# Prologue and first block of a two-branch transformer kernel rewritten: loads in quarters in the order of need, all weight residues on VectorE, gates turned into columns and later modulation spread over the phases

## The chip, the cores and the metric

The kernel runs on one core of one Trainium2 chip. The metric is the device time of one launch in microseconds (us), the median of several runs. The kernel before takes 2714.03 us (median of 3 runs, 2713.08 to 2714.76). PE is TensorE, DVE is VectorE, ACT is ScalarE, POOL is GpSimd, and SP is the queue that issues every DMA here.

## The reference, cut to what matters

x has 2 sequences of 4096 tokens and 512 features. Two branches follow one another, each behind a layer norm that is modulated by a row computed from a small condition vector c.

```python
mod = (silu(c) @ wmod).reshape(2, 6, 1, -1)          # c is 2 x 512, wmod is 512 x 3072
sa, ca, ga, sb, cb, gb = (mod[:, q] for q in range(6))
ga = (2 * (ga >= 0) - 1) * maximum(abs(ga), 0.25)     # gb in the same way
h = layernorm(x) * (1 + ca) + sa
# attention branch, on h: each of six inputs is a mixture of a token and the one before it
lin = lambda mix, W: (h + (prev - h) * mix) @ W.T
r, g, alpha = sigmoid(lin(x_r, W_r)), sigmoid(lin(x_g, W_g)), sigmoid(lin(x_a, W_a))
decay, k, v = exp(-softplus(lin(x_w, W_w))), tanh(lin(x_k, W_k)), lin(x_v, W_v)
state[t] = state[t-1] * decay[t] + (alpha * k * v)[t]
m = group_norm(r * state, groups of 32) * gn_w + gn_b
x = x + ga * ((m * g) @ W_out.T + b_out)
# feed-forward branch
h = layernorm(x) * (1 + cb) + sb
x = x + gb * (relu(h @ W1 + b1) @ W2 + b2)
```

## The kernel before, in words

The 8192 tokens are cut into 16 blocks of 512. The attention branch runs over all blocks, writes its raw output to DRAM, and the feed-forward branch then runs over all blocks. Five instruction streams, one for each engine, are written by hand and tied by semaphores; the order of the code is the order of execution on each engine.

Every product of fp32 numbers is made of three matmuls in a rounded fp32 format: high times high, high times residue, residue times high (`split_product`, lines 63 to 65). A weight therefore has to be split before use: the high part is a cast of the raw weight (`weight_hi`, L142, on ACT) and the residue is raw minus high (`weight_lo`, L148). The six projections stand in the order w, k, a, v, r, g and are called phases m = 0 to 5; W_out is number 6. In the kernel before, POOL makes the residues of weights 0, 1, 3, 5 and 6, and DVE those of 2 and 4.

In the attention branch a block has 24 pieces (6 phases of 4 chunks of 128 features). For piece n, ACT scales the previous token (`scale_prev`, L629), DVE adds the scaled current token (`mix_piece`, L936), ACT takes the high part (`hi_piece`, L637; its target and that of L941 lie in the weight tiles, and the profile names them w_hi and w_lo), and DVE takes the residue (`lo_piece`, L941). PE then runs 12 matmuls of 128x512 on the piece (`project`). A block has 6 x 48 = 288 such matmuls; from block 1 on another 48 stand between phases 4 and 5, the output projection of the block before (the rows whose inputs are y_hi and y_lo).

The rest of a block belongs to DVE and ACT: ACT drains PSUM through sigmoid or tanh (L667), DVE multiplies, scans over time, transposes and does the group norm. The layer norm of block i+1 is done while block i runs. Its rows are transposed by DVE in 32x32 squares (`turn_rows`) and put together by 16 DMAs (`exchange_rows`, L414), and ACT applies the modulation (`modulated`, L696) to get hT. DVE may not write the tile `turned` for block i (L986) before the exchange of block i+1 has landed, since both use that tile.

The prologue: SP loads c, two 1 MB parts of wmod (scale and shift), constants, x of block 0, and the weights. PE makes the two modulation rows (2x512, L155), ACT copies them out of PSUM, PE turns them into columns (L164), DVE writes them to `modulation` (L175). DVE normalizes x of block 0, PE transposes it (L558), ACT modulates it.

In block 0, PE also makes the gate row of the attention branch (`gate_rows`, L182) after phase 1, the two rows for the feed-forward modulation after phase 2, turns them after phase 4, and makes the feed-forward gate row there. `gate_out` (L191 to L202) works on a gate as two rows of 512 on 2 partitions in six dependent DVE steps, and the gate rows are stored to DRAM, to be broadcast later. The stores stand on SP's queue ahead of the exchange of rows for block 1.

## Time and profile before

| quantity | value |
|---|---|
| median of the runs | 2714.03 us (3 runs) |
| the profiled execution's own time | 2714.11 us |
| its span, from first to last instruction | 2712.3 us |
| PE busy | 2656.2 us (98%), 11600 instructions |
| DVE busy | 1819.8 us (67%), 2961 instructions |
| ACT busy | 1118.9 us (41%), 1828 instructions |
| POOL busy | 716.2 us (26%), 514 instructions |
| mean granted TensorE clock | 0.990 |

The profiled execution is 0.08 us from the median, so a sum made against it can be carried over as it stands; 1.8 us of its time lie outside the span. A busy share is a mean over very different stretches. The page's second part cuts the span in 40 slices of 68 us: in the first two PE is busy 7 tenths and 9 tenths, with a granted clock of 8 tenths, and in all others but the last it is busy 9 tenths or more (the highest digit) at a clock of 9 tenths or more. Waits that matter are therefore to be looked for in the first two slices.

### The profile page before, as it was taken

The page shows a single profiled execution, that of the slowest core. Times are in us where ns is not written, and L with a number is a line of the kernel's source. Part 1 is how long each engine was busy: PE and PEld are TensorE (multiplying, and loading weights), DVE is VectorE, ACT ScalarE, POOL GpSimd, SP SyncE. Part 2 cuts the span into 40 slices and gives each one's busy share as a digit, 9 for nine tenths or more (in the row PEclk, how much of TensorE's full clock was granted, in tenths as well). Part 3 has the DMA queues.
Part 4 walks back from the last instruction along what each step waited for, and adds up shares of the span by engine and source line. Part 5 has one row for each costly group of instructions (what it writes and reads, how often), then busy time and mean ns, then how long its engine had stood idle before and what let it go on. Part 6 is the DMA issues. An engine that isn't in the chain of part 4 may idle for free.

```text
span 2712.3 us, 35267 instructions
## 1 busy us (share of the span) xinstructions
PE 2656.2 (98%) x11600; PEld 2176.6 (80%) x11600; DVE 1819.8 (67%) x2961; ACT 1118.9 (41%) x1828; POOL 716.2 (26%) x514
## 2 busy tenths in 40 slices
PE   7799999999999999999999999999999999999998
PEld 5478888888888888887778888888888888888887
DVE  7699999999999999999654454445445454445541
ACT  5376776677777776676411111111111111111111
POOL 2032222221122222220422222222222232222222
PEclk8899999999999999999999999999999999999999
DMA  6111111111111111124311212022111212022110
GB/s 234 31 24 39 45 35 45 46 46 46 32 38 39 46 34 43 47 61 115 122 40 39 62 46 62 15 62 56 52 45 33 62 46 62 15 62 58 50 31 16
DMA packets 317807, 141.33 MB, mean 52 GB/s; under 512 B 265160, under 2 KB 265288, under 8 KB 317776
## 3 DMA queue, kind: packets, MB, share of 16 engines
q1 hardware_dynamic: 317776, 140.93, 19.6%
q8 instruction: 18, 0.29, 0.0%
q14 instruction: 13, 0.11, 0.0%
HBM read 74.82 MB, written 33.57 MB: 40 GB/s over the span
## 4 chain that ended last, share of the span: by engine, by line
PE 92%; DVE 4%; SPq 1%; issue 1%; ACT 1%; DMA 0%; POOL 0%; ACTq 0%; DVEq 0%
PE ps L63 30%; PE ps L65 30%; PE ps L64 30%; SPq L414 1%; PE ps L155 1%; DVE w_lo L941 0%; SPq L1455 0%; DVE mixed_in L936 0%; DVE w_lo L148 0%; ACT w_hi L142 0%; ACT w_hi L637 0%; DMA wmod_y<-in_wmod 0%; DVE g_sig L1023 0%; DVE turned L986 0%; DVE g_sum L996 0%
## 5 line engine op out<-in xcount | busy, mean ns | idle before, releaser
L1674 POOL TENSOR_TENSOR hid_lo<-hid,hid_hi 128x512 fp32r<-128x512 f32 x256 | 377.9, 1476 | 972.4 <-DVE hid_hi L1621 972.4
L63 PE MATMUL ps<-w_hi 128*128 128x512 f32 x1536 | 603.1, 393 | 31.1 <-DVE w_lo L941 16.1
L1540 ACT ACTIVATE hid<-ps,b 128x512 f32<-128x512 f32 x256 | 176.2, 688 | 1036.7 <-PE ps L65 1036.6
L64 PE MATMUL ps<-w_lo,w_hi 128*128 128x512 f32 x1536 | 601.0, 391 | 0.0
L65 PE MATMUL ps<-w_hi,w_lo 128*128 128x512 f32 x1536 | 600.7, 391 | 0.0
L1621 DVE CAST hid_hi<-hid 128x512 fp32r<-128x512 f32 x256 | 109.3, 427 | 723.9 <-PE ps L65 599.3
L63 PE MATMUL ps<-w_hi,hid_hi 128*128 128x512 f32 x1024 | 399.2, 390 | 2.4 <-POOL hid_lo L1674 2.4
L63 PE MATMUL ps<-h_hi,w_hi 128*128 128x512 f32 x1024 | 398.9, 390 | 2.6 <-DVE h_lo L1151 1.3
L64 PE MATMUL ps<-w_lo,hid_hi 128*128 128x512 f32 x1024 | 399.0, 390 | 0.0
L65 PE MATMUL ps<-w_hi,hid_lo 128*128 128x512 f32 x1024 | 398.8, 389 | 0.0
L65 PE MATMUL ps<-h_hi,w_lo 128*128 128x512 f32 x1024 | 398.4, 389 | 0.0
L64 PE MATMUL ps<-h_lo,w_hi 128*128 128x512 f32 x1024 | 398.4, 389 | 0.0
L63 PEld LDWEIGHTS ps<-w_hi 128*128 128x128 f32 x1536 | 290.4, 189 | 98.5 <-issue 22.0
L637 ACT ACTIVATE w_hi<-mixed_in 128x512 fp32r<-128x512 f32 x384 | 242.2, 631 | 300.7 <-PE ps L65 269.6
L65 PEld LDWEIGHTS ps<-w_hi,w_lo 128*128 128x128 f32 x1536 | 290.4, 189 | 60.8
L64 PEld LDWEIGHTS ps<-w_lo,w_hi 128*128 128x128 f32 x1536 | 290.7, 189 | 60.0
L941 DVE TENSOR_TENSOR w_lo<-mixed_in,w_hi 128x512 fp32r<-128x512 f32 x384 | 273.4, 712 | 66.1 <-ACT w_hi L637 65.3
L936 DVE SCALAR_TENSOR_TENSOR mixed_in<-hT,unmix,mixed_in 128x512 f32<-128x512 f32 x384 | 293.4, 764 | 1.7 <-ACT mixed_in L629 1.6
L629 ACT ACTIVATE mixed_in<-hT,mix 128x512 f32<-128x512 f32 x384 | 273.9, 714 | 6.2 <-DVE w_lo L941 6.1
L1294 POOL TENSOR_TENSOR g_var<-g_sum,share 128x16 f32<-128x16 f32 x64 | 32.7, 511 | 825.8 <-DVE g_sum L1007 825.8
L63 PEld LDWEIGHTS ps<-h_hi,w_hi 128*128 128x128 f32 x1024 | 192.4, 188 | 44.4 <-DVE h_lo L1151 2.3
L63 PEld LDWEIGHTS ps<-w_hi,hid_hi 128*128 128x128 f32 x1024 | 192.5, 188 | 42.6 <-POOL hid_lo L1674 2.8
(111 smaller groups left out, 3369.2 us busy)
## 6 DMA issues: line engine op xcount, KB each, us to landing
x2t<-in_x SPq DMA_DIRECT2D x32, 1024.0 KB, 5.4
o<-o_stage SPq DMA_DIRECT2D x64, 256.0 KB, 2.0
x2t<-turned SPq DMA_DIRECT2D x240, 64.0 KB, 2.3
xn<-o SPq DMA_DIRECT2D x15, 1024.0 KB, 6.2
xn<-hT SPq DMA_DIRECT2D x240, 64.0 KB, 2.3
out<-x2t SPq DMA_DIRECT2D x15, 1024.0 KB, 8.1
w_raw<-in_W SPq DMA_DIRECT2D x8, 1024.0 KB, 6.8
wmod_y<-in_wmod SPq DMA_DIRECT2D x4, 1024.0 KB, 10.0
```

The lines of the kernel that those rows point to most:

```text
L63: pe.matmul(acc, a_hi, b_hi, start=first, stop=False)
L64: pe.matmul(acc, a_hi, b_lo, start=False, stop=False)
L65: return pe.matmul(acc, a_lo, b_hi, start=False, stop=last)
L155: last = pe.matmul(rows, silu[:, k, :], wmod_group[:, k, :], start=k == 0, stop=k == KC - 1)
L629: act.activation(mixed_in[:, n % F32_RING], hT[:, c, 0:TOK], ACT.Copy, scale=mix[:, n:n + 1]).then_inc(prev_scaled, 1)
L637: act.activation(in_hi[:, n % HI_RING], mixed_in[:, n % F32_RING], ACT.Copy)\
L936: dve.scalar_tensor_tensor(made, hT[:, c, 1:1 + TOK], unmix[:, n:n + 1], made, ALU.mult, ALU.add).then_inc(mix_ready, 1)
L941: dve.tensor_tensor(in_lo[:, n % HI_RING], mixed_in[:, n % F32_RING], in_hi[:, n % HI_RING].bitcast(F32), ALU.subtract)\
L1294: pool.tensor_tensor(g_var[:, c, :], g_sum[:, c, :], share[:], ALU.mult)\
L1540: act.activation(hid[:, j % 2], up_bank[j % 2], ACT.Relu, bias=b1[:, j:j + 1])\
L1621: dve.tensor_copy(hid_hi[:, j % 2], hid[:, j % 2]).then_inc(hid_hi_set, 1)
L1674: pool.tensor_tensor(hid_lo[:, j % 2], hid[:, j % 2], hid_hi[:, j % 2].bitcast(F32), ALU.subtract).then_inc(hid_lo_set, 1)
```

## The change

The two parts of wmod that block 0 needs are loaded as four quarters of the contraction (each with both parts), x of block 0 as four groups of 128 tokens between them, and the weight of phase 0 as four quarters; most constants move behind the weight of phase 1. PE takes the modulation quarter by quarter. The shift row leaves PSUM on DVE, the scale row on ACT. The transposes of x go to four banks of their own. All weight residues are made by DVE. Each of the four later rows (attention gate, feed-forward scale, shift, gate) is made by PE behind a phase of its own (0 to 3), copied by ACT, and turned into columns by PE behind the next. The gates are then computed on 128x8 elements and stored to DRAM column by column, two DMAs for each row of DRAM. The body of block 0 is written out apart (`first_body`) on PE, ACT and DVE. The bodies of the other blocks keep their order.

```diff
-def gate_out(dve, gate, raw, bias, rows, step, before):
+def gate_columns(dve, gate, raw, columns, step, before):
...
-        load_wmod("scale", 1)
-        load_wmod("shift", 0)
-        loads = [(ident, identity), (mix, mixes), (gn_wb, gn), (keep, keep_in), (b1, b1_in)]
-        load_x(0)
-        load_weight(0)
+        def store_gate(row, slot):
+            part = gate_cols[:, slot].rearrange("p (c b) -> p c b", b=batches)
+            for b in range(batches):
+                sp.dma_start(gate_views[row][:, :, b], part[:, :, b], allow_slow_non_contiguous=True)\
+                  .then_inc(gates_out, 16)
...
+        for k in range(2):
+            load_wmod_part(k)
+        for s in range(SUB):
+            sp.dma_start(xt[:, s], x_view[s]).then_inc(x0_in[s] if s < SUB - 1 else x_in, 16)
+        for k in range(2, KC):
+            load_wmod_part(k)
...
-        sp.wait_ge(gate_step, 2 * GATE_STEPS)
-        sp.dma_start(gate_views[2], gate).then_inc(gates_out, 16)
+        store_gate(0, 0)
+        sp.wait_ge(biased, 1)
+        store_gate(1, 1)
         exchange_rows(1)
```

On PE, block 0, with `later_rows(m)` the row of a phase and `turn_later(m - 1)` its turning:

```diff
+        def first_body():
+            for m in range(NP):
+                for k in range(KC):
+                    project(0, m, k)
+                if m == 0:
+                    pe.wait_ge(h_ready, KC)
+                if 1 <= m < NP - 1:
+                    turn_later(m - 1)
+                if m < NP - 2:
+                    later_rows(m)
```

On ACT, the prologue:

```diff
+        for c in range(KC + 1):
+            if c < KC:
+                modulated(0, (c,))
+            if c > 0:
+                hi_piece(0, c - 1)
+            scale_prev(0, c)
```

On DVE, the prologue:

```diff
+        for k in range(KC):
+            dve.wait_ge(w0_in[k], 16)
+            dve.tensor_copy(w_hi[:, 0, k], w_raw[:, 0, k]).then_inc(early_hi_set, 1)
+            weight_lo(dve, early_hi_set, k + 1, w_raw[:, 0, k], w_hi[:, 0, k], w_lo[:, 0, k],
+                      w_ready[0])
+            mix_piece(0, k)
+            lo_piece(0, k)
+        split_lo(1)
```

On POOL, behind `layer_norm_rstd(0)`:

```diff
-        for k in range(KC):
-            weight_lo(pool, w0_hi_set, k + 1, w_raw[:, 0, k], w_hi[:, 0, k], w_lo[:, 0, k],
-                      w_ready[0])
-        split_lo(1)
-        body(0, False, True)
+        layer_norm_rstd(1)
```

The queue of SP at the program's start, in the kernel before (wmod_y takes the scale and the shift part, g_sig the gate part, w_raw the raw weights, x2t the rows of x):

```order
L422 DMA cT<-in_cT 128x8
L390 DMA wmod_y<-in_wmod 128x4x512 x2
L427 DMA ident<-in_identity 128x128
L427 DMA mix<-in_mix 128x24
L427 DMA gn_wb<-in_gn 128x8
L427 DMA keep<-in_keep 128x17
L427 DMA b<-in_b 128x16
L400 DMA x2t<-in_x 128x4x512
L394 DMA w_raw<-in_W_w 128x4x512
L394 DMA w_raw<-in_W_k 128x4x512
```

The same place on the same queue in the changed kernel:

```order
L432 DMA cT<-in_cT 128x8
L422 DMA wmod_y<-in_wmod 128x2x512 x2
L436 DMA x2t<-in_x 128x512 x4
L422 DMA wmod_y<-in_wmod 128x2x512 x2
L439 DMA ident<-in_identity 128x128
L440 DMA mix<-in_mix 128x24
L442 DMA w_raw<-in_W_w 128x512 x4
L393 DMA w_raw<-in_W_k 128x4x512
```

The same bytes are asked for up to the weight of phase 1, less three small constants; x stands between the halves of the modulation.

DVE from the layer norm of block 0 to the first residues of a piece, in the kernel before:

```order
L175 TENSOR_SCALAR modulation<-ps 128x4 x4
L903 TENSOR_SCALAR keep_now<-keep 128x1
L906 TENSOR_SCALAR current<-modulation 128x8
L921 TENSOR_SCALAR x2t<-x2t,less_mean,rstd 128x512 x4
L1140 CAST w_hi<-w_raw 128x512 x4
L936 SCALAR_TENSOR_TENSOR mixed_in<-hT,unmix,mixed_in 128x512 x2
L941 TENSOR_TENSOR w_lo<-mixed_in,w_hi 128x512
L936 SCALAR_TENSOR_TENSOR mixed_in<-hT,unmix,mixed_in 128x512
L941 TENSOR_TENSOR w_lo<-mixed_in,w_hi 128x512
```

The same place on DVE in the changed kernel:

```order
L995 TENSOR_SCALAR x2t<-x2t,less_mean,rstd 128x512 x4
L945 COPY rows_sb<-ps 2x512
L1241 TENSOR_SCALAR unmix<-mix 128x24
L171 TENSOR_SCALAR modulation<-ps 128x4 x4
L980 TENSOR_SCALAR current<-modulation 128x8
L1247 CAST w_hi<-w_raw 128x512
L148 TENSOR_TENSOR w_lo<-w_raw,w_hi 128x512
L1010 SCALAR_TENSOR_TENSOR mixed_in<-hT,unmix,mixed_in 128x512
L1015 TENSOR_TENSOR w_lo<-mixed_in,w_hi 128x512
```

The layer norm now stands ahead of the modulation, and each quarter of the first weight is cast and subtracted by DVE just before the piece that meets it.

DVE behind phase 3 of block 0 in the kernel before, from the last product with v to the first scan:

```order
L959 TENSOR_TENSOR x2t<-x2t,ps 128x512 x2
L175 TENSOR_SCALAR modulation<-ps 128x4 x4
L191 COPY o_stage<-ps 2x512
L193 SCALAR_TENSOR_TENSOR o_stage<-o_stage 2x512
L195 TENSOR_SCALAR o_stage<-o_stage 2x512
L198 SCALAR_TENSOR_TENSOR o_stage<-o_stage 2x512
L200 SCALAR_TENSOR_TENSOR o_stage<-o_stage 2x512
L202 TENSOR_TENSOR o_stage<-bias,o_stage 2x512
L936 SCALAR_TENSOR_TENSOR mixed_in<-hT,unmix,mixed_in 128x512
L941 TENSOR_TENSOR w_lo<-mixed_in,w_hi 128x512
L967 SCALAR_TENSOR_TENSOR x2t<-decay,state,x2t 128x512
```

The same place on DVE in the changed kernel:

```order
L1033 TENSOR_TENSOR x2t<-x2t,ps 128x512 x2
L148 TENSOR_TENSOR w_lo<-w_raw,w_hi 128x2048
L1010 SCALAR_TENSOR_TENSOR mixed_in<-hT,unmix,mixed_in 128x512
L1015 TENSOR_TENSOR w_lo<-mixed_in,w_hi 128x512
L1041 SCALAR_TENSOR_TENSOR x2t<-decay,state,x2t 128x512
```

The columns of the modulation and the feed-forward gate have left this place for the end of block 0; the residue of W_out stands in it.

## Rows read from the trace of the kernel before

**Rows 1.** The page's fourth part: shares of the chain that ended last, by engine.

```profile
PE 92%; DVE 4%; SPq 1%; issue 1%; ACT 1%; DMA 0%; POOL 0%; ACTq 0%; DVEq 0%
```

**Rows 2.** PE's waits, 0 to 330 us (total, times, longest in us).

```profile
PE ps L63 <- DVE w_lo L941: 16.1, 3, 11.9
PE ps L63 <- issue: 5.4, 1, 5.4
```

**Rows 3.** Busy us (instructions) of each engine by window, granted clock, DMA share, GB/s.

```profile
100.00:120.00 20.00, 14.05 (x51) 9.98 (x48) 12.91 (x20) 5.92 (x11) 0.00 (x0) 0.83 0.34 54
120.00:140.00 20.00, 7.33 (x16) 5.29 (x17) 19.22 (x30) 12.45 (x21) 0.00 (x0) 0.60 0.16 52
180.00:200.00 20.00, 20.00 (x90) 16.37 (x89) 19.62 (x31) 11.36 (x21) 0.00 (x0) 1.00 0.30 54
```

**Rows 4.** Timeline of PE: first matmul of the output projection in blocks 1, 2.

```profile
194.48 0.39 PE L63 MATMUL ps<-w_hi,y_hi 128*128 128x512 f32 x1
...
270.64 0.39 PE L63 MATMUL ps<-w_hi,y_hi 128*128 128x512 f32 x1
```

**Rows 5.** Timeline of the prologue (start us, us, engine, line, operation, idle before).

```profile
6.66 9.44 PE L155 MATMUL ps<-wmod_y,silu 128*2 128x512 f32 x16 [6.66 <-DMA wmod_y<-in_wmod]
...
12.46 2.48 DVE L910 BATCH_NORM_STATS2 stats<-x2t 128x6 f32<-128x512 f32 x4 [1.85 <-DMA x2t<-in_x]
...
15.91 1.02 POOL L1285 TENSOR_TENSOR rstd<-var_eps,half 128x4 f32<-128x4 f32 x1 [14.90 <-DVE var_eps L80]
...
18.07 1.91 DVE L921 TENSOR_SCALAR x2t<-x2t,less_mean,rstd 128x512 f32<-128x512 f32 x4
...
21.33 0.78 ACT L696 ACTIVATE hT<-ps,current 128x512 f32<-128x512 f32 x1 [4.61 <-PE ps L558]
...
27.71 0.77 PE L63 MATMUL ps<-w_hi 128*128 128x512 f32 x1 [3.01 <-DVE w_lo L941]
```

**Rows 6.** The DMA view, 0 to 100 us in 40 slices.

```profile
GB/s 10 301 403 332 396 389 385 388 386 387 49 360 333 401 390 388 388 231 9 0 0 0 3 224 199 0 0 7 0 0 0 0 0 0 0 0 0 0 0 0
```

**Rows 7.** Timeline at the residue of weight 1, and a free residue.

```profile
28.64 4.57 POOL L148 TENSOR_TENSOR w_lo<-w_raw,w_hi 128x2048 fp32r<-128x2048 f32 x1 [1.61 <-ACT w_hi L142]
...
29.11 4.64 DVE L941 TENSOR_TENSOR w_lo<-mixed_in,w_hi 128x512 fp32r<-128x512 f32 x1 [0.88 <-ACT w_hi L637]
...
34.33 0.68 DVE L941 TENSOR_TENSOR w_lo<-mixed_in,w_hi 128x512 fp32r<-128x512 f32 x1
```

**Rows 8.** Instructions on the raw weights (count: ns min/median/max, first and last start).

```profile
L142 ACT ACTIVATE w_hi<-w_raw x14: 1894/1908/1931, 26.7 to 1348.0; 128x2048 fp32r<-128x2048 f32 x14
L148 DVE TENSOR_TENSOR w_lo<-w_raw,w_hi x10: 2249/2280/2289, 45.1 to 1357.2; 128x2048 fp32r<-128x2048 f32 x10
```

**Rows 9.** Timeline at the end of block 0.

```profile
100.98 0.68 DVE L191 COPY o_stage<-ps 2x512 f32<-2x512 f32 x1 [3.21 <-issue]
...
105.26 11.67 SPq L414 DMA_DIRECT2D x2t<-turned  x16
...
118.69 1.52 ACT L696 ACTIVATE hT<-x2t,current 128x512 f32<-128x512 f32 x2 [7.04 <-DMA x2t<-turned]
...
131.67 0.79 PE L63 MATMUL ps<-w_hi 128*128 128x512 f32 x1 [11.88 <-DVE w_lo L941]
```

**Rows 10.** The chain of waits, a gate row (start us, us, what).

```profile
53.20 3.52 PE ps L182 x8
```

**Rows 11.** The page's sixth part: the exchange (count, KB each, us to landing).

```profile
x2t<-turned SPq DMA_DIRECT2D x240, 64.0 KB, 2.3
```

**Rows 12.** The page's fifth part: the four steps of a piece (busy, mean ns, idle before).

```profile
L637 ACT ACTIVATE w_hi<-mixed_in 128x512 fp32r<-128x512 f32 x384 | 242.2, 631 | 300.7 <-PE ps L65 269.6
...
L941 DVE TENSOR_TENSOR w_lo<-mixed_in,w_hi 128x512 fp32r<-128x512 f32 x384 | 273.4, 712 | 66.1 <-ACT w_hi L637 65.3
L936 DVE SCALAR_TENSOR_TENSOR mixed_in<-hT,unmix,mixed_in 128x512 f32<-128x512 f32 x384 | 293.4, 764 | 1.7 <-ACT mixed_in L629 1.6
L629 ACT ACTIVATE mixed_in<-hT,mix 128x512 f32<-128x512 f32 x384 | 273.9, 714 | 6.2 <-DVE w_lo L941 6.1
```

More of the change, by code:

```diff
@@ L200, in gate_out @@
     dve.scalar_tensor_tensor(gate, raw, 2.0, gate, ALU.mult, ALU.subtract).then_inc(step, 1)
-    dve.wait_ge(step, before + 5)
-    dve.tensor_tensor(raw, bias, gate, ALU.mult).then_inc(step, 1)
 def attention(nc, ctx, x, o_out, gate_dram, mixes, w_proj, w_out, b_out, gn, cT_in, wmod, w1_view,
@@ L1081, in body @@
                 piece(i, 16 + c)
-                if before and c < KC - 1:
+            use_v(i, 2)
+            use_v(i, 3)
+            split_lo(NP)
+            for c in range(KC):
+                piece(i, 20 + c)
+                scan(i, c)
+            for c in range(KC):
+                use_r(i, c)
+                turn(i, c, EXCHANGE)
+                if c == 1:
+                    mix_piece(1, 0)
+                elif c > 1:
+                    piece(1, c - 2)
+                if c > 0:
+                    group_sum(i, c - 1)
+            group_center(i, 0)
+            group_sum(i, 3)
+            group_center(i, 1)
+            group_variance(i, 0)
+            group_center(i, 2)
+            group_variance(i, 1)
+            piece(1, 2)
+            group_center(i, 3)
+            piece(1, 3)
+            group_variance(i, 2)
+            take_later(1)
+            take_later(2)
+            feed_forward_gate()
+        def body(i):
+            j = i - 1
+            dve.wait_ge(x_in, 16 * (i + 2))
+            piece(i, 4)
+            group_variance(j, 3)
+            layer_norm_stats(i + 1, 0)
+            piece(i, 5)
+            layer_norm_stats(i + 1, 1)
+            layer_norm_stats(i + 1, 2)
+            piece(i, 6)
+            group_scale(j, 0)
+            layer_norm_stats(i + 1, 3)
+            piece(i, 7)
+            layer_norm_moments(i + 1)
+            set_current(i + 1)
+            for c in range(KC):
+                piece(i, 8 + c)
+                turn_back(j, c)
+                if c < KC - 1:
+                    group_scale(j, c + 1)
+                else:
+                    gate_y(j, 0)
+            for c in range(KC):
+                piece(i, 12 + c)
+                if c < KC - 1:
+                    gate_y(j, c + 1)
+                turn_rows(i + 1, c)
+            for c in range(KC):
+                if c == KC - 1:
+                    use_v(i, 0)
+                use_a(i, c)
+                if c == KC - 1:
+                    use_v(i, 1)
+                piece(i, 16 + c)
+                if c < KC - 1:
                     y_lo_chunk(j, c)
@@ L1301, in group_rstd, with body @@
                 .then_inc(g_rstd_set, 1)
[L1303 to L1316 removed]
+        def body(i):
+            for c in range(KC):
+                group_rstd(i - 1, c)
+            layer_norm_rstd(i + 1)
         pool.memset(share[:], 1.0 / GROUP).then_inc(const_set, 1)
```

465 lines of the change are left out of this document (230 added, 235 removed).

## The prediction, as put on record before the changed kernel ran

> **What bounds the kernel now.** I read the chain that ended last, then PE's waits, then busy time by windows, then the timeline of the first 200 us. The chain lies on PE for 92% of the span [rows 1], so a microsecond is worth something only where PE stands or runs at the low clock. Nearly all of that is early: PE waits 16.1 us for residues of pieces and 5.4 us once more in the first 330 us [rows 2]; between 100 and 140 us it is busy 21.4 us of 40, at a granted clock of 0.83 and 0.60, while from 180 us on it is busy all the time at 1.00 [rows 3].
>
> The steady part gives PE's price. The output projections of blocks 1 and 2 start at 194.48 and 270.64 us [rows 4], so a block takes 76.16 us, and each of its 336 matmuls 0.2267 us. From the start of block 1 to its output projection stand 240 matmuls, 54.4 us. If PE had not lost anything there, block 1 would have begun at 194.5 - 54.4 = 140.1 us. I call this its effective start; what the change moves it by, it moves the end by, as the order behind it is kept. Block 0 itself has 288 matmuls, 65.3 us. So some 75 us of the first 140 are other things: 27.7 us before the first piece [rows 5], four rows of gates and modulation at 3.5 us each [rows 10], waits and the low clock.
>
> **Part 1, the prologue.** The first three rates of 2.5 us slices sum to 1.8 MB by 7.5 us, then 2.6 MB by 10, 3.6 by 12.5 and 4.6 by 15 us [rows 6]. Before, 1.05 MB (passed at 5.7 us) released PE at 6.66, and x (3.2 MB with all ahead of it, passed at 11.6) released DVE at 12.46 [rows 5]: a load is seen 0.9 us after its bytes are through. With the new order the first modulation quarter (0.52 MB) is there at 5.1 us, the second at 6.6, the last of x (2.1 MB) at 9.4, the modulation's last two at 10.9 and 12.2, the quarters of the first weight at 13.0 to 15.1. Sixteen passes took 9.44 us [rows 5] and would take 7.04 at the pace of eight in 3.52 [rows 10]; the excess of 2.4 us is the low clock, 5.5 passes at double length. Begun at 5.1 with no quarter late, PE ends at 14.5.
> The x side is not last: statistics of the last group by 10.1, 1.0 us of small steps and 1.0 of POOL [rows 5] to 12.1, the layer norm's 1.9 to 14.0. From the end of the modulation to `current` I take 1.9 us (copy 0.7 on DVE, turning 0.3, columns and current 0.6, handovers 0.3): 16.4 us, against an hT that began at 21.33 before. Then hT 0.8, scaling 0.7, mix 0.7, high part 0.6, residue 0.7 [rows 5, 12]: the first piece's matmul at 20.0 instead of 27.71. That is a gain of 7.7 us, of which 2 to 3 come from POOL no longer being in DVE's way and from ACT no longer doing hT of three more chunks first. Bounds: 17.5 us, if handovers cost nothing and the low clock does not recur, and 27.7, as before. I take 20.0, as each term but the handovers has a row.
> The next three pieces need per piece on DVE a cast 0.4, residues 0.6 and 0.6, mix 0.7 and one wait for ACT 0.6, 2.9 us in all; PE takes 12 x 0.2267 = 2.7 us each, and the first 4.8 at the low clock, so PE is not kept waiting. Phase 0 ends at 20.0 + 10.9 + 2.0 (ten matmuls at the low clock) = 32.9.
>
> **Part 2, residues on DVE.** A residue on POOL took 4.57 us, and the piece residue on DVE that began 0.5 us later lasted 4.64 us instead of 0.68 [rows 7]: POOL's operation stops DVE's. The same work on DVE takes 2.28 us [rows 8]. So four whole weights on POOL cost DVE about 4 x 4.0 us of standing and now cost 4 x 2.28, and the quarters of weight 0 add 4 x 0.6 for a similar stall saved. DVE gets lighter by some 7 us, not heavier. I checked the one that is tight: the residue of weight 1 follows ACT's cast of 1.9 us [rows 8], done at 30.9, and is ready at 33.2; piece 4 is ready at 35.3. PE does the attention gate's row (3.5 us) after phase 0 and comes at 36.4. Slack 1.1 us; without that row between, PE would wait 2.4.
> The others have more: by the same walk piece 8 is ready at 48.7 for 51.2, piece 12 at 60 for 66, piece 16 at 72 for 80.6. ACT waits for the raw weight 4 at about 45.6; it lands by 43, if the loads after 23.6 us go at the rate of before.
>
> **Part 3, rows and gates.** PE's work stays: four rows at 3.5 us. The turning is now 4 times 0.3 us. The wait of 3.2 us that ends in the row copy at 100.98 and the five steps after it, which held piece 20 and so PE for 5.4 us [rows 2, 9], are gone: the feed-forward gate stands behind everything in block 0, on 8 columns instead of 512. Cost there: nine small operations on 8 columns or fewer, an estimate of 1.5 us of DVE behind piece 3 of block 1, ahead of piece 5.
>
> **Part 4, the exchange for block 1.** Before, it was issued from 105.26 to 116.9 us behind the last gate store, ACT waited 7.0 us for it, and PE 11.9 us more [rows 9]. Now it waits only for `turned`, full at about 66.5 us, and for four gate stores. It is done at 66.5 + 11.7 + 2.3 [rows 9, 11] = 80.5 us, and is asked for at about 93: 12.5 us of cover. The stores write single elements of 4 bytes, which no row shows. Bounds: below, the issue share of an exchange DMA, 11.67/16 = 0.7 us; above, an issue plus landing each, 3.0 us [rows 9, 11]. Four of them after 56.5 us are done by 68.5 even then, 2 us into the cover. I take 0.7 and price zero.
>
> **Sum for block 0.** 20.0 + 65.3 (288 matmuls) + 2.0 (low clock) + 14.1 (rows) + 1.2 (turning) = 102.6 us for PE's arrival at block 1. What is late next is the join. Block 0 has no output projection between phases 4 and 5, so DVE has 10.9 us less to finish block 0 and prepare pieces 0 to 3 of block 1. By the walk, piece 0 is ready at 100.8 and piece 1 at 103.9, both in time, but the high part of piece 2 now stands on ACT behind the four sigmoids of phase 5 and two squares: 107.5, its residue at 109.3, for 108.2 on PE. One microsecond late: 103.7. I add 1.4 us for handovers that a walk misses, from the 0.2 to 0.4 us gaps between dependent steps in the same stretch of before. Effective start 105.1 instead of 140.1: 35.0 us less.
>
> The last block gets two element stores and a wait for them on SP, ahead of the loads of two broadcast rows that DVE adds between two pieces. The wait of one landing, 3 us by the exchange [rows 9, 11], I take as hidden, since these loads are issued before the last block starts and first used in its second phase, 10.9 us in; an estimate for stores of twice that is 0 to 2 us, and it stands in the range.
>
> The sum against the profiled execution: 2714.1 - 35.0 = 2679.1; its own time is 0.1 us above the median, so I forecast 2679.
>
> **Rivals.** *A, the join is the new bound.* DVE works 19.2 of 20 us in the join of before [rows 3] and the new one has the same work with no output phase. If each of its 15 or so dependent steps between the last r output and piece 2 takes 0.4 us more, PE loses 6 to 8 us more: 2686. For it: DVE's share. Against: the POOL stalls are gone. *B, the prologue gives nothing.* Quarters of 256 KB could stream slower than whole loads. If the rate fell from 390 to 200 GB/s, the modulation would end 5 us later, at 19.5 to 20, and the first piece at 25: 2684; with no gain at all 2687. Against: even at the exchange's pace of one DMA in 0.7 us [rows 9], quarters of 262 KB are asked for at 375 GB/s, nearly the rate of rows 6. *C, the element stores take over, slower than before.* If each of the four takes s us in turn, the exchange ends at 56.5 + 4s + 14 and costs 4s - 22.5 us once s passes 5.6; it eats the whole 35 us from s = 14.4, and with s = 18 gives 2729. For it, only that 512 elements go each alone; against it, that one exchange DMA also moves 512 runs (of 128 bytes) and takes 0.7 + 2.3 us [rows 9, 11]. *D, all handovers hide:* no late piece at the join, 2676.
>
> On C a page speaks against the change. The Trainium skill, "DMA: Bandwidth & Descriptors", section "Rules for kernel authors", says that a strided last dimension becomes one descriptor for each element and should be rearranged. By the rule alone no time follows for this store; no run here shows it yet. On B the same page, section "Measured (HBM→SBUF, 128 partitions, SWDGE, issued from GpSimd)", advises batches of 1 MiB or more; the quarters go against it, though there it speaks of single transfers, and the rows of this kernel are of loads that queue up.
>
> **How the numbers follow.** Forecast (2677 to 2682) 0.56; A 0.17; B 0.10; C 0.03; D and a little better 0.14. The range takes in the forecast, A, B and D down to 2674: 2674 to 2688, with under 2 in 10 outside. A change of 0.2% is 5.4 us, about what a measurement of this kernel can tell from none. Faster by more than that has all of the forecast, A, B and D, 0.97; slower has C's upper part, 0.02; 0.01 lies between.
>
> **What would show it.** First product matmul at 20.0 us (L63), phase 0's end near 33, no residue on POOL and no DVE piece step above 0.8 us in block 0, the exchange issued before 85 us and no ACT wait for it, no PE wait above 1.5 us between 33 and 100 us, and the output projection of block 1 at 159.5 us. A first piece after 23 us speaks for B; a PE wait above 4 us for a residue at 103 to 115 us for A; an exchange issued after 90 us for C. A shift of the output projection of block 1 that differs from the shift of the end would refute that all behind it is kept.

## The result, and the profile after

| quantity | before | after |
|---|---|---|
| median of the runs | 2714.4 us (2713.08 to 2715.16, 4 runs) | 2689.1 us (2687.76 to 2689.49, 4 runs) |
| ratio after to before | | 0.9907, 95% interval 0.9895 to 0.9919 |
| the profiled execution's own time | 2714.11 us | 2687.76 us |
| its span | 2712.3 us | 2685.7 us |
| mean granted TensorE clock | 0.990 | 0.997 |

The changed kernel is 25.3 us faster by the medians. The forecast was 35 us faster, 2679, with a range up to 2688: the sign and most of the size came true, and the time lies 1.1 us above the range. The profiled execution was the fastest of the four, 1.3 us below their median. Of the first and fourth part of the page after:

```profile
PE 2647.8 (99%) x11608; PEld 2170.1 (81%) x11608; DVE 1807.3 (67%) x2968; ACT 1119.4 (42%) x1829; POOL 688.5 (26%) x506
...
PE 92%; DVE 4%; DMA 1%; ACT 1%; SPq 1%; issue 1%; POOL 0%; ACTq 0%; DVEq 0%
```

PE's busy time fell by 8 us, although it ran eight instructions more: a matmul at the low clock counts as busy for longer, and there is less low clock now. The other 18 of the 26.6 us of span were waiting. PE's waits from 0 to 330 us, which answer to [rows 2] (total, times, longest):

```profile
PE ps L540 <- DMA wmod_y<-in_wmod: 5.7, 2, 5.1
PE ps L63 <- DVE w_lo L1015: 4.2, 2, 3.0
PE ps L63 <- ACT x2t L688: 2.2, 1, 2.2
PE ps L63 <- ACT decay L688: 1.7, 1, 1.7
```

The 16.1 us for residues have become 4.2 and the 5.4 are gone. Two waits for ACT's draining of PSUM remain. The one for decay is new. The one for x2t is not: the kernel before has it at the same place of block 1, and [rows 2] leave it out. On PE, before:

```profile
162.95 0.50 PE L63 MATMUL ps<-w_hi 128*128 128x512 f32 x1 [2.24 <-ACT x2t L667]
```

The timeline of PE after shows where its waits stand:

```profile
5.06 5.48 PE L540 MATMUL ps<-wmod_y,silu 128*2 128x512 f32 x8 [5.06 <-DMA wmod_y<-in_wmod]
...
20.44 0.47 PE L63 MATMUL ps<-w_hi 128*128 128x512 f32 x1 [3.05 <-DVE w_lo L1015]
...
32.72 3.60 PE L155 MATMUL ps<-g_sig,silu 128*2 128x512 f32 x8
...
110.54 0.50 PE L63 MATMUL ps<-w_hi 128*128 128x512 f32 x1 [1.16 <-DVE w_lo L1015]
...
119.35 0.50 PE L63 MATMUL ps<-w_hi 128*128 128x512 f32 x1 [1.71 <-ACT decay L688]
...
132.75 0.50 PE L63 MATMUL ps<-w_hi 128*128 128x512 f32 x1 [2.21 <-ACT x2t L688]
...
164.19 0.39 PE L63 MATMUL ps<-w_hi,y_hi 128*128 128x512 f32 x1
...
240.35 0.39 PE L63 MATMUL ps<-w_hi,y_hi 128*128 128x512 f32 x1
```

The first product is at 20.44 us where [rows 5] had 27.71, and from 33 us to the wait that ends at 110.54 PE waits for nothing. The last two rows answer to [rows 4]. A block still takes 76.16 us, and both output projections have come 30.29 us earlier. The span, however, is only 26.6 us shorter: 3.7 us are lost again between there and the end. Measured from the output projection of block 2, 2441.66 us followed before and 2445.35 follow now. So two things are to be explained, a gain of 30.3 instead of 35.0 at the start, and a loss of 3.7 that was priced at zero.

**The start of block 1.** From the matmul at 110.54, which is the first on piece 2, back over the 24 matmuls of pieces 0 and 1 (5.4 us) the effective start is 105.1 us, the predicted number. What came after it was not in the sum: the waits of 1.71 and 2.21 us, some 0.3 us for each restart, 4.5 us in all; 164.19 - 54.4 = 109.8 is 4.7 above 105.1. The kernel before has a loss there too. Its first matmul on piece 2 is at 142.42 us, which is an effective start of 137.0, while its output projection gives the 140.1 of the prediction: 3.1 us are lost behind piece 2, most of it in the wait of 2.24 us. So up to piece 2 the change gains 31.9 us, and behind it 1.6 us are lost again. The order of ACT and DVE behind the wait for x2t, after:

```profile
131.40 0.81 ACT L738 ACTIVATE square_normed<-square_normed,gn_wb 128x512 f32<-128x512 f32 x1 [0.77 <-DVE square_normed L1091]
132.12 1.06 ACT L688 ACTIVATE x2t<-ps 128x512 f32<-128x512 f32 x2
```

ACT drains phase 1 (132.12 us) only behind a step of the group norm of block 0, and that step waits for DVE; PE goes on at 132.75. DVE has no gap from 94 to 127 us. Windows of the kernel after, which answer to [rows 3]:

```profile
100.00:120.00 20.00, 17.13 (x75) 13.56 (x74) 19.68 (x40) 12.78 (x22) 11.42 (x10) 1.00 0.14 52
120.00:130.00 10.00, 10.00 (x46) 8.25 (x45) 9.59 (x22) 6.73 (x12) 5.62 (x5) 1.00 0.01 2
```

DVE is the third engine of a row: 19.68 of 20 us.

**The last block.** Timeline of SP, DVE and PE at its start, after:

```profile
1170.97 1.11 SPq L429 DMA_DIRECT2D f_gate_rows<-gate_cols  x2
1182.86 0.33 SPq L483 DMA_DIRECT2D rows_sb<-o_gate_rows  x1
...
1187.61 1.29 DVE L1273 TENSOR_TENSOR x2t<-x2t,rows_sb 128x512 f32<-128x512 f32 x2 [4.53 <-DMA rows_sb<-o_bias_rows]
...
1201.95 0.50 PE L63 MATMUL ps<-w_hi 128*128 128x512 f32 x1 [2.65 <-ACT x2t L688]
```

The broadcast rows are asked for 11.9 us after the element stores of the feed-forward gate, DVE stands 4.53 us for them, and PE then waits 2.65 us. The DMA view gives the time from issue to landing (the last number). For 1170.5 to 1184.5 us, in 40 slices of 0.35 us:

```profile
DMA  1999128999999970000000000000000000000000
...
rows_sb<-o_gate_rows SPq DMA_DIRECT2D x1, 256.0 KB, 4.0
...
f_gate_rows<-gate_cols SPq DMA_DIRECT2D x2, 2.0 KB, 10.5
```

The queues move nothing from 1175.8 us on, and SP, which waits for the stores' semaphore, goes on 7 us later (1182.86).

### The profile page after: what moved, and what is told of

It is laid out like the page before. It is cut to its first block, busy times and chain, and to the rows that moved or that the text cites. A ratio compares the mean times of both kernels' runs of the same rounds, so it can differ in the third digit from the quotient of the medians.

```text
span 2685.7 us, 35293 instructions
## 1 busy us (share of the span) xinstructions
PE 2647.8 (99%) x11608; PEld 2170.1 (81%) x11608; DVE 1807.3 (67%) x2968; ACT 1119.4 (42%) x1829; POOL 688.5 (26%) x506
## 4 chain that ended last, share of the span: by engine, by line
PE 92%; DVE 4%; DMA 1%; ACT 1%; SPq 1%; issue 1%; POOL 0%; ACTq 0%; DVEq 0%
PE ps L63 30%; PE ps L65 30%; PE ps L64 30%; DVE w_lo L1015 1%; PE ps L155 1%; DVE mixed_in L1010 0%; DMA f_gate_rows<-gate_cols 0%; SPq L413 0%; SPq L1553 0%; DVE w_lo L148 0%; ACT w_hi L658 0%; DMA wmod_y<-in_wmod 0%; ACT w_hi L142 0%; DVE square_normed L1091 0%; DVE g_sig L1097 0%
## 5 line engine op out<-in xcount | busy, mean ns | idle before, releaser
L1015 DVE TENSOR_TENSOR w_lo<-mixed_in,w_hi 128x512 fp32r<-128x512 f32 x384 | 264.3, 688 | 69.9 <-ACT w_hi L658 69.3
L1010 DVE SCALAR_TENSOR_TENSOR mixed_in<-hT,unmix,mixed_in 128x512 f32<-128x512 f32 x384 | 283.0, 737 | 0.8 <-ACT mixed_in L650 0.7
```

Source lines behind the costliest of these rows:

```text
L1010: dve.scalar_tensor_tensor(made, hT[:, c, 1:1 + TOK], unmix[:, n:n + 1], made, ALU.mult, ALU.add).then_inc(mix_ready, 1)
L1015: dve.tensor_tensor(in_lo[:, n % HI_RING], mixed_in[:, n % F32_RING], in_hi[:, n % HI_RING].bitcast(F32), ALU.subtract)\
```

## The experiments

What each is compared with stands in its table row: the median, the ratio to the kernel before, run alongside (with its 95% interval), the start of the output projection of block 1 in the profiled execution (after: 164.19), and what follows from the same matmul of block 2 to the end of the span (after: 2445.35). Most expectations number their theories; a number holds within its own expectation, and what it stands for is said there. Theory 1 of the first expectations and of two_rows_in_join, where it is about DVE's backlog, is theory 5 of the last heading.

| run | median us | ratio | output of block 1 | from block 2 to the end |
|---|---|---|---|---|
| after | 2689.1 | 0.9907 [0.9895, 0.9919] | 164.19 | 2445.35 |
| store_late | 2686.91 | 0.9898 [0.9882, 0.9915] | 167.10 | 2442.54 |
| rows_in_join | 2685.39 | 0.9898 [0.9881, 0.9914] | 161.37 | 2444.97 |
| both_late | 2683.16 | 0.9888 [0.9872, 0.9905] | 162.73 | 2442.61 |
| pool_back | 2690.99 | 0.9917 [0.9901, 0.9934] | 166.35 | 2445.69 |
| filler | 2689.2 | 0.9907 [0.9890, 0.9923] | 164.21 | 2447.3 |
| x_behind | 2693.75 | 0.9924 [0.9908, 0.9941] | 169.07 | 2447.1 |
| exchange_first | 2709.43 | 0.9984 [0.9974, 0.9993] | 189.98 | 2442.1 |
| two_rows_in_join | 2684.78 | 0.9893 [0.9876, 0.9909] | 162.23 | 2443.1 |
| steady_order_in_join | 2683.16 | 0.9888 [0.9871, 0.9904] | 162.28 | 2443.2 |
| both_late_late_tail | 2683.36 | 0.9888 [0.9872, 0.9905] | 162.93 | 2441.7 |
| steady_order_and_late_tail | 2681.5 | 0.9881 [0.9865, 0.9898] | 159.58 | 2443.3 |

The runs of one kernel spread over 0.8 to 4.6 us. So neither median differences under about 2 us nor a single start of block 1's output are read as effects below, unless a wait in the trace says the same. The 2441.66 us of the kernel before belong in the last column too.

### The element stores in the last block (store_late)

The same kernel, with the stores of the feed-forward gate behind the two broadcast loads, and the wait for them only ahead of the load that reads them:

```diff
         load_x(blocks, 0)
-        sp.wait_ge(gate_step, 2 * GATE_STEPS)
-        store_gate(2, 2)
-        sp.wait_ge(gates_out, 3 * 16 * batches)
+        sp.wait_ge(gates_out, 2 * 16 * batches)
         for q in range(2):
             sp.dma_start(rows_sb[:, q], gate_dram[q][:, 0:D].partition_broadcast(P))\
               .then_inc(first_in, 16)
+        sp.wait_ge(gate_step, 2 * GATE_STEPS)
+        store_gate(2, 2)
...
+        sp.wait_ge(gates_out, 3 * 16 * batches)
```

> The changed kernel, with the two element stores of the feed-forward gate row and the wait for them moved behind the loads of the two broadcast rows in the last block. Theory 1 (the stores' landing, 9.4 to 11.3 us, holds those loads, DVE waits 4.5 us and PE 2.65 us and what follows): DVE's wait of 4.5 us and PE's waits of 2.65 and 0.25 us in the last block go, the output projection of block 1 starts at 164.2 as in the changed kernel, and the time falls by 3.0 to 3.7 us. Rival (the PE wait in the last block comes from DVE's backlog after an earlier end, not from the stores): the waits stay and the time is within 0.5 us.

Timeline of SP and DVE of this kernel at the same place:

```profile
1173.89 0.55 SPq L481 DMA_DIRECT2D rows_sb<-o_gate_rows  x1
...
1174.95 1.30 SPq L429 DMA_DIRECT2D f_gate_rows<-gate_cols  x2
...
1185.91 1.29 DVE L1274 TENSOR_TENSOR x2t<-x2t,rows_sb 128x512 f32<-128x512 f32 x2
```

The load is issued half a microsecond behind that of x, DVE's row has no wait any more, and PE's 2.65 us wait in the last block is gone. From block 2 to the end it takes 2.8 us less. The last column of the table says the same over all kernels: the five with the stores ahead of the loads have 2445.0 to 2447.3 (mean 2446.1), the six with the stores behind 2441.7 to 2443.3 (mean 2442.7), and the two without element stores 2441.66 and 2442.1. So the landing costs 3.3 us, most of the 3.7; what is left over is within the spread of a group. The median gained 2.2 us, less than the 3.0 to 3.7 expected, and block 1's output was expected at 164.2 and came at 167.10. In the profiled execution the granted clock was 0.50 from 20 to 25 us and 0.88 from 25 to 30, which had made PE 1.3 us late by piece 2 of block 1, and 0.83 from 130 to 140, which added the other 1.6.

### The modulation rows in the join (rows_in_join, both_late)

rows_in_join puts the last row (the feed-forward gate's) behind phase 4 instead of phase 3, and turns it behind phase 5, so PE has 4 us of other work that much closer to block 1 while DVE prepares it. Both_late is this with store_late.

```diff
-                if 1 <= m < NP - 1:
+                if 1 <= m < NP - 2:
                     turn_later(m - 1)
-                if m < NP - 2:
+                if m < NP - 3:
                     later_rows(m)
+                elif m == NP - 2:
+                    later_rows(m - 1)
+                elif m == NP - 1:
+                    turn_later(m - 2)
...
```

(ACT's copy of the row moves with it.)

> The changed kernel, with the row of the feed-forward gate made by PE behind phase 4 instead of phase 3, and turned behind phase 5. PE's work is the same; 3.6 us of it stand where PE waits for DVE. Theory 1 (the three PE waits at 110 to 133 us, 5.1 us together, are DVE's backlog of block 0's tail): the backlog has 3.6 us longer, the waits shrink to 1.5 to 2 us and the time falls by 3 to 3.6 us. Rival (they are waits of the order on ACT, such as the drains of phases 0 and 1 behind pieces, which come at a fixed distance whatever DVE has in hand): the waits stay and the time is within 1 us.

> store_late and rows_in_join in one kernel. Both theories 1: the gains add, 6 to 7.3 us below the changed kernel, about 2682.5 us. If one of the rivals holds, only the other's part is there.

PE's waits of both_late, 0 to 330 us:

```profile
PE ps L541 <- DMA wmod_y<-in_wmod: 5.7, 2, 5.2
PE ps L63 <- DVE w_lo L1020: 3.0, 1, 3.0
PE ps L63 <- ACT x2t L693: 2.2, 1, 2.2
PE ps L63 <- ACT decay L693: 0.4, 1, 0.4
```

The residue wait of piece 2 (1.16) is gone and that for decay fell from 1.7 to 0.4; rows_in_join has the same numbers. The wait for x2t did not move, 2.2 us in all three kernels, as in the kernel before. The three waits fell from 5.1 to 2.7 us, not to the 1.5 to 2 expected: theory 1 holds for two of them, and for x2t the rival's sign came. The medians are 3.7 us below the changed kernel (3 to 3.6 expected) and 5.9 (6 to 7.3 expected). So the wait for x2t does not depend on PE's arrival alone; what sets it is looked for under theory 5.

### All residues on DVE (pool_back)

The residues of weights 3, 5 and 6 back on POOL; everything else as after.

```diff
-            split_lo(3)
...
-            split_lo(5)
...
-            split_lo(NP)
...
+        for m in (3, 5, NP):
+            weight_lo(pool, w_hi_set, m, w_raw[:, m], w_hi[:, m], w_lo[:, m], w_ready[m])
```

> The changed kernel, with the residues of weights 3, 5 and 6 given back to POOL. Theory 1 (a residue on POOL stops DVE for some 4.4 us, against 2.28 us of DVE's own work): three DVE operations of 4.5 to 5.2 us again. In the middle of block 0 DVE has slack, so the time rises by 0 to 3 us; a residue that falls into DVE's full stretch shows on PE. Rival (DVE's load is what counts, and POOL takes 6.8 us off it): the time falls by 1 us or more.

Timeline of POOL and DVE, then the windows of the whole core (POOL is the fifth engine) in this kernel:

```profile
47.13 4.51 POOL L148 TENSOR_TENSOR w_lo<-w_raw,w_hi 128x2048 fp32r<-128x2048 f32 x1
47.25 4.94 DVE L1015 TENSOR_TENSOR w_lo<-mixed_in,w_hi 128x512 fp32r<-128x512 f32 x1 [0.56 <-ACT w_hi L658]
...
59.62 4.63 POOL L148 TENSOR_TENSOR w_lo<-w_raw,w_hi 128x2048 fp32r<-128x2048 f32 x1 [7.98 <-ACT w_hi L142]
...
60.00:80.00 20.00, 20.00 (x86) 13.69 (x85) 19.20 (x17) 13.52 (x22) 8.97 (x2) 1.00 0.25 38
80.00:100.00 20.00, 20.00 (x83) 14.04 (x82) 19.79 (x31) 12.90 (x23) 0.00 (x0) 1.00 0.10 16
```

With three residues (6.8 us of work) taken from it, DVE is busy 56.02 us of the 60 between 40 and 100, against 53.47 in the kernel after. It executed 17 instructions from 60 to 80 and was busy 19.20 us. That is [rows 7] again: each of the three residues on POOL meets an operation of DVE, and these last 4.94, 4.00 and 5.10 us, until POOL is done. The Trainium skill, "SBUF — State Buffer", section "SBUF: two separate sides", calls the pair of ports that the two share an exclusive lock for the whole instruction, not a split of bandwidth; this trace agrees, as the DVE residue that began 0.12 us behind POOL's ended 0.55 us behind it. The kernel lost about 2 us (2690.99 against 2689.1). Block 1's output is 2.2 us later, and two waits of PE at 52.29 and 54.75 us, 0.73 and 0.83 us with their restarts, make most of it; the kernel after has no wait there. So this part of the change is a real, small gain.

### Theory 3, the clock behind the first wait (filler)

PE waits 3.05 us for the first piece. In the profiled executions of kernels that are the same up to there, the matmuls behind that wait run at the full clock in some (granted clock 1.00 from 20 to 25 us in after and both_late) and partly at the low one in others (0.70 in rows_in_join, 0.50 in store_late). Filler runs 20 transposes that nobody uses in that wait.

```diff
+            if c == KC - 1:
+                for n in range(20):
+                    pe.transpose(ps[:, 0, n % SUB * P:(n % SUB + 1) * P], xt[:, n % SUB, 0:P], ident[:])
```

> The changed kernel, with 20 extra transposes (of rows already in place, into a bank that phase 0 starts anew) between the transposes of chunks 2 and 3 of block 0: PE works through most of the 3.05 us in which it waits for the first piece. Theory 3 (whether phase 0 runs at the low clock differs from run to run, at 0 to 2.9 us, and this is where the runs of one kernel differ): phase 0 at a granted clock of 1.00, no more matmuls of 0.63 us there, the median falls by 1 to 2 us and the runs spread less. Rival (the extra transposes only delay chunk 3, and the spread comes from elsewhere): the time stays within 0.5 us, or rises.

In its profile the wait is 0.86 us and the clock 1.00 for all of block 0; block 1's output starts at 164.21, as in the profiled execution after. The median is 2689.2 against 2689.1. The gain of 1 to 2 us was not there, and the four runs spread over 1.6 us, as the 1.7 of the changed kernel. The profile can't say more, since that of the changed kernel had the clock at 1.00 without filler. Two things differ between the profiled executions by 1 to 3 us. One is the clock: from 20 to 30 us as said, and 0.83 instead of 1.00 from 130 to 140 us in store_late and both_late. The other is the way from block 2 to the end, which was 2 us longer in filler than in after, with no new wait. What sets these from one execution to the next is open.

### The order of the loads (x_behind)

x of block 0 behind all four modulation quarters, instead of between them:

```diff
-        for k in range(2):
+        for k in range(KC):
             load_wmod_part(k)
         for s in range(SUB):
             sp.dma_start(xt[:, s], x_view[s]).then_inc(x0_in[s] if s < SUB - 1 else x_in, 16)
-        for k in range(2, KC):
-            load_wmod_part(k)
```

> The changed kernel, with x of block 0 loaded behind all four modulation quarters instead of between them; the bytes are the same. Theory 5 (x and the modulation are both close to the bound at the start): the last of x is there at 12.2 us instead of 9.4, the layer norm ends at 16.8 and the first piece at 22 to 22.5 instead of 20.4, so the time rises by 1.5 to 2 us. Rival (the modulation alone sets the start, and its quarters now come earlier): the first piece comes at 20 us or before, no loss.

Timeline of PE in its prologue:

```profile
5.16 9.41 PE L538 MATMUL ps<-wmod_y,silu 128*2 128x512 f32 x16 [5.16 <-DMA wmod_y<-in_wmod]
16.70 1.00 PE L583 MATMUL ps<-ident,x2t 128*128 128x128 f32 x4 [2.14 <-DVE x2t L993]
23.15 0.77 PE L63 MATMUL ps<-w_hi 128*128 128x512 f32 x1 [1.75 <-DVE w_lo L1013]
```

PE's modulation is no sooner done, the transposes wait 2.14 us for the layer norm, and the first product is 2.7 us later, this time at the low clock (0.50 until 25 us). It costs 4.6 us, where 1.5 to 2 were expected. The place of x between the quarters is worth 2.7 us of that by itself; the rest came with the low clock behind it. Quarters of 256 KB and 512 KB did stream: the first modulation quarter released PE at 5.06, predicted 5.1.

### Theory 4, the exchange alone (exchange_first)

The kernel before, with one line moved: the exchange of rows for block 1 ahead of the last gate row's store.

```diff
+        exchange_rows(1)
         sp.wait_ge(gate_step, 2 * GATE_STEPS)
         sp.dma_start(gate_views[2], gate).then_inc(gates_out, 16)
-        exchange_rows(1)
```

> The kernel before, with the exchange of rows for block 1 issued ahead of the last gate store instead of behind it. Theory 4 (the exchange's lateness costs what DVE waited for it, 5.9 us, as DVE needs 12 us from there to the first residue of block 1): ACT's 7.0 and DVE's 5.9 us go, the first piece of block 1 comes at 125.8 instead of 131.7, and the time falls by 5.5 to 7 us, to about 2708. Rival (as the prediction had it, the exchange is the largest part of the gain; PE's wait of 11.9 us goes with it): the time falls by 10 us or more.

Timeline of SP and of PE there (the last nine of the sixteen DMAs; the first is issued at 69.86 us):

```profile
74.72 6.01 SPq L414 DMA_DIRECT2D x2t<-turned  x9
...
125.68 0.79 PE L63 MATMUL ps<-w_hi 128*128 128x512 f32 x1 [6.13 <-DVE w_lo L941]
```

PE's wait in [rows 9], 11.88 us, is 6.13, and piece 0 comes at 125.68, as expected. The time is 4.8 us less, a little under the 5.5 to 7 expected, as a wait of 0.66 us for decay has come in behind. The late exchange was a real wait and is worth some 5 us by itself; what then holds piece 0 of block 1 is DVE, behind the gate steps and the pieces of [rows 9].

### Theory 5, DVE is behind (two_rows_in_join, steady_order_in_join, and the two late tails)

All have the late stores; in the two late tails they come later still, at the end of the last block. Two_rows_in_join moves a second row of modulation into the join: the shift row behind phase 4, the gate row into phase 5 after its second chunk.

```diff
                     project(0, m, k)
+                    if m == NP - 1 and k == 1:
+                        turn_later(2)
+                        later_rows(3)
...
```

> The changed kernel with the late store of the last block (as store_late), and with two rows, feed-forward shift and gate, moved into the join: the shift row behind phase 4, the gate row in the middle of phase 5. PE's work is the same, and 7.2 us of it stand where DVE is behind. Theory 1 (the join's waits are DVE's backlog): the wait of 2.2 us for the drain of phase 1 and that of 0.4 us in both_late go too, so the time falls by 2 to 3 us below both_late, to 2680 to 2681. Rival (that wait comes from the order of block 1 itself, where the drain of phase 1 stands behind the group norm's scaling): it stays at 2.2 us and the time is that of both_late, 2683.

Its waits in block 1 stayed (decay 0.39, x2t 2.22), though PE had 4 us of other work more, and its median, 2684.78, is the rival's and not the 2680 to 2681 of its theory 1. The timelines of DVE and ACT show a reason:

```profile
105.38 0.69 DVE L1089 TENSOR_REDUCE g_sum<-square_normed 128x16 f32<-128x512 f32 x1 [2.27 <-ACT square_normed L742]
...
102.19 2.64 ACT L696 ACTIVATE g_sig<-ps 128x512 f32<-128x512 f32 x4 [3.08 <-PE ps L65]
104.72 1.14 ACT L742 ACTIVATE square_normed<-turned 128x512 f32<-128x512 f32 x2
```

ACT's squares stand behind its drain of phase 5, so DVE's sum over them waits for PE to finish phase 5. Work that PE is given there delays DVE as well. The later blocks have another order: squares first, then the drain in two halves. Steady_order_in_join writes this order into block 0, on ACT and on DVE:

```diff
             hi_piece(i + 1, 0)
             scale_prev(i + 1, 2)
+            group_square(i, 0)
+            group_square(i, 1)
             hi_piece(i + 1, 1)
             scale_prev(i + 1, 3)
             copy_rows(3)
-            out_of_psum(i, 5, range(KC))
-            group_square(i, 0)
-            group_square(i, 1)
             hi_piece(i + 1, 2)
             scale_prev(i + 1, 4)
+            out_of_psum(i, 5, (0, 1))
             hi_piece(i + 1, 3)
             scale_prev(i + 1, 5)
+            out_of_psum(i, 5, (2, 3))
             group_square(i, 2)
```

(on DVE pieces (1,0) and (1,1) move from between the turns to behind the centring of chunks 0 and 1.)

> two_rows_in_join with the order of the later blocks in the join of block 0: ACT squares chunks 0 and 1 before it drains phase 5, and DVE centres, sums and prepares pieces (1,0) and (1,1) in turn. Theory 5 (the wait for ACT's drain of phase 1 in block 1 comes from DVE running behind in the join, of which 2.27 us is a wait for a square that stands behind the drain of phase 5 on ACT): the 2.27 us wait of DVE goes, the matmul's wait for ACT's x2t at 130.8 (2.22 us) falls to under 0.5, output of block 1 starts at 160.5 or before (162.23 in two_rows_in_join), time 2682 to 2683. Rival (what paces block 1 there is DVE's own work, which has no gap, or the ring of pieces behind PE): the wait stays over 1.5 us and the time is 2684 to 2686; pieces (1,0) and (1,1) come later in this order, and a wait at the block's first matmul of 1 us or more would take it to 2686.

Steady_order_and_late_tail also takes four of the gate's five steps out of the join and makes them in the last block:

```diff
         def feed_forward_gate():
             dve.wait_ge(later_turned, len(LATER))
-            gate_columns(dve, gate_cols[:, 2], gate_cols[:, 3], later_columns[3], gate_step, GATE_STEPS)
+            dve.tensor_copy(gate_cols[:, 3], later_columns[3]).then_inc(gate_step, 1)
...
+            gate_tail(dve, gate_cols[:, 2], gate_cols[:, 3], gate_step, GATE_STEPS)
             part_lo(1, 0, w1_ready[0])
```

> steady_order_in_join and in addition the four short steps that make the feed-forward gate from its columns moved from the join into the end of the last block, with its stores; only the copy out of PSUM stays. Theory 5: DVE is 0.8 us further ahead (four steps, 0.17 us each and 0.2 from start to start); if a wait for x2t is left, it falls by up to 0.8 us, else nothing. Time 2681.5 to 2683, against 2682 to 2683 for steady_order_in_join. Rival: no change to steady_order_in_join, within 0.3 us.

And both_late_late_tail does only that, in the old order:

> both_late with the same four steps moved into the last block, and the order of the join left as it is. In both_late DVE has no gap from 92 to 124 us, so what is taken off its work must show: theory 5 expects the waits for decay (0.4 us) and x2t (2.2 us) to sum to 0.8 us less, output of block 1 at 161.9 instead of 162.73, and 2682.4 against both_late's 2683.16. Rival (ACT or the ring paces block 1): waits as before, 2683.2.

PE's waits, 0 to 330 us, first of steady_order_in_join:

```profile
PE ps L63 <- DVE w_lo L1024: 3.0, 1, 3.0
PE ps L63 <- ACT x2t L696: 1.4, 1, 1.4
```

of both_late_late_tail:

```profile
PE ps L63 <- DVE w_lo L1025: 3.0, 1, 3.0
PE ps L63 <- ACT x2t L698: 1.9, 1, 1.9
```

and of steady_order_and_late_tail:

```profile
PE ps L63 <- DVE w_lo L1029: 3.3, 3, 3.0
PE ps L63 <- ACT x2t L701: 0.3, 1, 0.3
```

with its window:

```profile
100.00:120.00 20.00, 20.00 (x91) 16.24 (x90) 19.13 (x42) 15.97 (x29) 17.00 (x13) 1.00 0.00 0
```

The two waits for ACT in block 1, decay and x2t, sum to 2.6 us in two_rows_in_join and 1.4 with the steady order, 2.7 in both_late and 1.9 with the late tail alone, and 0.3 with both. The late tail took 0.7 us off, about the 0.8 expected; the steady order 1.2, where over 1.7 was expected, since 0.7 us of DVE's wait for the square was left. Together they all but end the wait, and PE is busy all 20 us. Block 1's output starts at 159.58, next to the 159.5 that was predicted for the change itself, in an execution whose granted clock was 1.00 from 20 us on; steady_order_in_join, at 0.50 from 20 to 25 us and 0.89 from 25 to 30, has it at 162.28, where 160.5 was expected. The medians follow for the last version (2681.5) and for the steady order (2683.16, expected 2682 to 2683); that of both_late_late_tail (2683.36, expected 2682.4) did not come down from both_late's 2683.16; its executions spread over 4.6 us and 0.7 cannot be told in them. The verdict on theory 5 rests on the waits. That for x2t stayed at 2.2 us whatever PE was given to do meanwhile, and shrank with what was taken out of DVE's way. The late tail in the old order is the clean case, since it takes nothing but DVE steps out of the join; the steady order changes ACT and DVE together, and their shares are not told apart. So DVE was late in block 1, and the drains of ACT that stand behind DVE's results made PE wait.

Steady_order_and_late_tail beats both kernels: 2681.5 us, 32.4 below the kernel before run alongside (2713.94) and 7.6 below the median of the changed kernel.

## Why the prediction was right or wrong

- **The bound, the prologue and block 0: right within 1.1 us, in part by terms that cancel.** First product 20.44 (20.0 predicted), end of phase 0 at 32.72 (32.9): the low clock of 2.0 us that was put into it did not come in the profiled execution, but the pieces came 3.1 us apart, paced by DVE, and not 2.7; the residue of weight 1 done in time and no wait from 33 us to the end of block 0. Rows with their turning cost 4.1 us each from end to start instead of 3.8, and block 1 begins at 103.7 instead of 102.6: the last turning starts at 92.42 us, phase 5 behind it at 92.76, and its 48 matmuls take 10.9.
- **Residues on DVE: right.** None on POOL, and no DVE piece step above 0.8 us in block 0. pool_back gives the size, 2 us.
- **The exchange: right.** Issued at 64.67 us with 11.90 us for 16 DMAs, no ACT wait for it.
- **Up to piece 2 of block 1: the right number, by luck in part.** Effective start 105.1 in both. PE arrived 1.1 us later than predicted (103.7 for 102.6) and was held 1.4 us, not the 1.0 of the walk and the 1.4 for handovers.
- **The join, the step that failed first.** The walk ended with piece 2, and 1.4 us of handovers were to stand for all that it left out. It had two more places to visit: the drains of phases 0 and 1 of block 1, which stand on ACT behind work that follows DVE. They cost 4.5 us. The subtraction hid this. The 140.1 us of the kernel before are measured at its output projection and hold 3.1 us lost behind piece 2, among them the wait of 2.24 us at 162.95; the 105.1 us hold nothing of the kind. Taking one from the other priced a wait at zero that the trace of before shows; like against like (137.0 and 105.1) the gain up to there is 31.9. Only 1.6 us of the 4.7 are new. The mechanism is rival A's, DVE as the bound of the join, in a weaker form and in a later place than named: A put 6 to 8 us more before piece 2, with a PE wait above 4 us there, and the runs showed 1.16 there and 4.7 us behind it, a sum of some 2 us less than A's.
- **The element stores, the step that failed second.** The landing was taken as at most that of an exchange DMA, 3.0 us with its issue, "an estimate for stores of twice that is 0 to 2 us". The landings were 9.2 and 10.7 us in block 0 and 10.5 in the last block. The upper end of the bound came from the wrong row: an exchange DMA has as many runs, but of 128 bytes, and stays in SBUF. In block 0 the cover took it. In the last block 3.7 us were lost, of which store_late gave back 2.8. The cover was there, but too short: in the kernel before the first load is issued at 1201.27 us and DVE takes the rows at 1213.29, 12.0 us later, and the store with its wait put 11.9 us ahead of the loads, which need 4 us of their own. The rule of the Trainium skill that was weighed on rival C ("DMA: Bandwidth & Descriptors", section "Rules for kernel authors") pointed at the danger, and it entered no term of the sum. The prediction's own sign for this step came: the output projection moved by 30.3 us and the end by 26.6, so not all behind it was kept.
- **The sum.** 2679.1 + 4.7 + 3.7 = 2687.5 against 2687.8 in the profiled execution. The last 1.3 us to the median lie within the spread between executions of one kernel (1.7 us here).
- **The range.** The cost of a late join (A) and of slow stores had been held for alternatives. Both came in part and together, each towards slower, and the range ended where one of them alone would.

## What to carry to other kernels

When work is taken out of a join, walk on past the first piece that the loaded engine touches: its lag shows where another engine's drain stands behind its results, here 16 and 29 us into the next block. When two effective starts are subtracted, measure both at the same matmul. Work that PE is given to "cover" the join helps only where DVE does not wait for the same phase of PE: here one row moved into the join took 2.4 us off the waits, and a second one, with one of them inside phase 5, nothing more. Price a store of single elements to DRAM by its own landing, here 9 to 11 us, and never let a load that is soon needed stand behind the wait for it on one queue. Write the one-off body in the order of the steady one unless a trace says otherwise.

## What the runs showed of the hardware

An element store (512 elements of 4 bytes from SBUF to DRAM) landed 9.2 to 10.7 us after its issue in the kernel after, in block 0 with the queues otherwise nearly idle, against 2.3 us for a transfer of 512 runs of 128 bytes inside SBUF. The DMA view, 54 to 67 us in 40 slices of 0.325 us, of the kernel after:

```profile
DMA  0000000255272500000000000000000500000560
...
o_gate_rows<-gate_cols SPq DMA_DIRECT2D x2, 2.0 KB, 9.2
o_bias_rows<-gate_cols SPq DMA_DIRECT2D x2, 2.0 KB, 10.7
```

And from the sixth part of its page, a store of whole rows (128 rows of 2 KB) from SBUF to DRAM:

```profile
o<-o_stage SPq DMA_DIRECT2D x64, 256.0 KB, 2.0
```

The stores are issued from 55.58 to 57.6 us and the queues are busy from 56.3 to 58.6; they then stand still for 6 us or more before the semaphores come. So the time is not in the moving of 2048 elements but behind it. The Trainium skill, "DMA: Bandwidth & Descriptors", section "Anatomy of one DMA — SWDGE (gpsimd) path", says that a transfer is only done when the target memory has confirmed its last byte, and that DRAM is the slowest to do so; the shape of this trace agrees, but that section of the Trainium skill gives about 2 us for all of it (for DMAs issued from GpSimd; these are issued from SP), and here it is 6 us or more for stores of single elements. The measurement decides. Going to DRAM does not alone make it so long, as the stores of rows landed in 2.0 us; nor do 512 runs alone, by the exchange's 2.3. Whether single elements would be as slow inside SBUF was not tried.
